# Key and query stacks of the attention scores: high and low halves kept in one tile, six DMAs for a group in place of nine

### What does this kernel compute?

```python
q = (x @ Wq + bq).reshape(B, S, N_HEAD, HEAD_DIM).transpose(0, 2, 1, 3)
k = (x @ Wk + bk).reshape(B, S, N_HEAD, HEAD_DIM).transpose(0, 2, 1, 3)
...
scores = jnp.einsum('bhqd,bhkd->bhqk', q / math.sqrt(HEAD_DIM), k)
scores = scores + attention_bias
scores = jnp.where(src_mask, -jnp.inf, scores.astype(jnp.float32))
probs = jax.nn.softmax(scores, axis=-1).astype(v.dtype)
```

### Which lines change?

The high and low halves of q become the two halves of one tile QX of 1024 columns, those of k of one tile KX. A group's stack is then built by six DMAs: one that writes each high row of q twice in a row, one for the low rows of q, and for each of the two heads one that writes the high and the low row of each feature of k to neighbouring partitions, and one that writes the high rows again. The rows of the stack stand in another order, the same for q and k. In Ks the columns of a head now lie together (head, unit, key) where they lay (unit, head, key), so a DMA writes 512 columns in one piece where it wrote two pieces of 256, and the matmul reads two pieces of 256 columns that lie 512 apart where it read 512 in one piece. The table of ticks is the same.

```diff
-        QU, QH, KU, KH, CX = ({x: sb(f"{n}{x}", [128, 512]) for x in (1, 3)} for n in ("QU", "QH", "KU", "KH", "CX"))
+        QX, KX = ({x: sb(f"{n}{x}", [128, 1024]) for x in (1, 3)} for n in ("QX", "KX"))
+        QH, KH = ({x: t[x][:, 0:512] for x in (1, 3)} for t in (QX, KX))
+        QU, KU = ({x: t[x][:, 512:1024] for x in (1, 3)} for t in (QX, KX))
+        CX = {x: sb(f"CX{x}", [128, 512]) for x in (1, 3)}
...
         def stack_done(D):
-            return 144 * (D // 4 + 1)
+            return 96 * (D // 4 + 1)
...
                         r = slice(32 * j, 32 * j + 32)
-                        for c, src in enumerate((QH[x], QU[x], QH[x])):
-                            S.op.dma_start(Qb[32 * c:32 * c + 32, :], src[r, :]).then_inc(d_st[J % 2], 16)
-                        for c, src in enumerate((KH[x], KH[x], KU[x])):
-                            for h in range(2):
-                                p, s = 32 * c + 16 * h, 32 * j + 16 * h
-                                S.op.dma_start(q3(Kb)[p:p + 16, :, 256 * h:256 * h + 256],
-                                               q3(src[:, :])[s:s + 16, :, :]).then_inc(d_st[J % 2], 16)
+                        S.op.dma_start(Qb[0:64, :], QX[x][r, 0:512].unsqueeze(1).broadcast_to([32, 2, 512])).then_inc(d_st[J % 2], 16)
+                        S.op.dma_start(Qb[64:96, :], QX[x][r, 512:1024]).then_inc(d_st[J % 2], 16)
+                        for h in range(2):
+                            s = slice(32 * j + 16 * h, 32 * j + 16 * h + 16)
+                            S.op.dma_start(Kb[32 * h:32 * h + 32, 512 * h:512 * h + 512],
+                                           KX[x][s, :].rearrange("p (b n) -> p b n", b=2)).then_inc(d_st[J % 2], 16)
+                            S.op.dma_start(Kb[64 + 16 * h:80 + 16 * h, 512 * h:512 * h + 512],
+                                           KX[x][s, 0:512]).then_inc(d_st[J % 2], 16)
...
-                        k2 = Ks[i][0:96, et * 512:et * 512 + 512].rearrange("p (h k) -> p h k", h=2)
+                        k2 = v2(Ks[i])[0:96, :, et * 256:et * 256 + 256]
```

### Where does the old version spend its time?

The page is one execution under the profiler, slowest core; times in us unless marked ns, Lnnn a source line. Parts: engine busy times, 40 slices in busy tenths (PEclk is TensorE's granted clock), DMA queues, the critical chain, the costliest instruction groups (busy, mean ns, idle before and its releaser), DMA issues.

```text
span 2637.3 us, 57930 instructions
## 1 busy us (share of the span) xinstructions
PE 2468.8 (94%) x19136; PEld 2005.4 (76%) x19136; DVE 1991.6 (76%) x7387; ACT 2110.4 (80%) x4694; POOL 1539.3 (58%) x1487
## 2 busy tenths in 40 slices
PE   6877999999999999999999999999999999999887
PEld 5655777778778777877787778778777877877775
DVE  6676777778787778878777877877787878777643
ACT  2556888888888888888888888888888888887864
POOL 2456665555666656566665656766565566655321
PEclk7898999999999999999999999999999999999998
DMA  5433444334344433334443333444433334443211
GB/s 202 122 113 99 121 115 120 108 95 112 105 123 119 119 108 107 104 102 125 123 117 105 108 105 102 124 122 117 118 109 93 108 113 127 118 118 94 60 29 33
DMA packets 178537, 287.67 MB, mean 109 GB/s; under 512 B 46080, under 2 KB 99328, under 8 KB 177984
## 3 DMA queue, kind: packets, MB, share of 16 engines
q1 hardware_dynamic: 178240, 283.97, 38.2%
HBM read 174.64 MB, written 8.45 MB: 69 GB/s over the span
## 4 chain that ended last, share of the span: by engine, by line
PE 66%; SPq 12%; POOL 6%; DMA 5%; DVE 5%; ACT 4%; issue 2%; POOLq 0%; DVEq 0%; ACTq 0%
PE bank L1526 17%; PE bank L1448 13%; PE bank L1549 9%; SPq L493 7%; PE bank L1564 6%; PE bank L1508 6%; PE bank L1539 6%; DMA Ks<-KU 4%; SPq L489 4%; POOL QU L561 2%; PE bank L1515 2%; PE bank L1702 2%; PE bank L1460 2%; ACT PB L1250 1%; PE bank L1574 1%
## 5 line engine op out<-in xcount | busy, mean ns | idle before, releaser
L1250 ACT ACTIVATE PB<-PB,mx 128x256 f32<-128x256 f32 (+1 forms) x2048 | 841.2, 474 | 46.7 <-DVE mx L1007 45.7
L576 POOL TENSOR_TENSOR BT<-BT,MN 128x1024 f32<-128x1024 f32 x256 | 556.7, 2185 | 130.7 <-DMA BT<-in_bias 130.0
L1549 PE MATMUL bank<-ident,PB 128*128 128x128 f32 x3584 | 483.1, 274 | 6.2 <-ACT PT L1255 2.6
L1007 DVE CUSTOM_DVE_ANT_0 PB<-bank,BT 128x256 f32<-128x256 f32 x1024 | 373.3, 420 | 131.9 <-PE bank L1539 126.2
L1549 PEld LDWEIGHTS bank<-ident,PB 128*128 128x128 f32 x3584 | 420.9, 141 | 57.6 <-ACT PB L1250 9.7
L1539 PE MATMUL bank<-Ks,Qs 96*128 96x512 f32 (+1 forms) x1024 | 362.5, 431 | 60.9 <-DMA Ks<-KU 53.3
L1448 PE MATMUL bank<-TN,WS_w 128*128 128x256 f16 x3072 | 381.1, 274 | 40.6 <-ACT BB L1276 22.2
L1014 DVE COPY PT<-bank 128x512 f32<-128x512 f32 (+1 forms) x512 | 316.0, 617 | 84.1 <-PE bank L1549 80.7
L1448 PEld LDWEIGHTS bank<-TN,WS_w 128*128 128x128 f16 x3072 | 286.5, 98 | 117.4 <-ACT BB L1276 38.2
L1007 DVE CUSTOM_DVE_ANT_0 PB<-bank,caus 128x128 f32<-128x128 f32 (+1 forms) x1024 | 303.4, 352 | 85.8 <-PE bank L1539 85.5
L1255 ACT ACTIVATE PT<-bank 128x512 f32<-128x512 f32 (+1 forms) x512 | 272.2, 532 | 85.3 <-PE bank L1549 84.8
(11 more groups left out here) (285 smaller groups left out, 4661.3 us busy)
## 6 DMA issues: line engine op xcount, KB each, us to landing
BT<-in_bias SPq DMA_DIRECT2D x256, 512.0 KB, 4.4
Qs<-QH SPq DMA_DIRECT2D x512, 64.0 KB, 2.4
Ks<-KH SPq DMA_DIRECT2D x1024, 32.0 KB, 2.0
Qs<-QU SPq DMA_DIRECT2D x256, 64.0 KB, 2.5
Ks<-KU SPq DMA_DIRECT2D x512, 32.0 KB, 2.0
XT<-in_xT SPq DMA_DIRECT2D x32, 256.0 KB, 5.4
X<-in_x SPq DMA_DIRECT2D x32, 256.0 KB, 2.8
AB<-ada_rows SPq DMA_DIRECT2D x32, 256.0 KB, 3.6
```

The lines of the kernel that those rows point to most:

```text
L576: G.op.tensor_tensor(v2(BT[k % 4]), v2(BT[k % 4]), MN[:, :].unsqueeze(1).broadcast_to([128, 2, 512]), ALU.add).then_inc(g_bt, 1)
L1007: V.op.tensor_tensor_reduce(PB[(2 * D + q) % 6][:, h * 256:h * 256 + w], bS[q][:, h * w:h * w + w], plus, -1.0, 3.0e38, ALU.add, ALU.min, ...
L1250: S.op.activation(o, o, ACT.Exp, scale=-1.0, bias=mx[u.layer][:, c:c + 1]).then_inc(a_exp, 1)
L1549: last = T.op.transpose(bP[h][:, c * 128:c * 128 + 128], PB[(2 * u.D + q) % 6][:, h * 256 + k * 128:h * 256 + k * 128 + 128], ident[:, :])
```

### How fast was the old version?

| what | value |
|---|---|
| median of 3 runs | 2640.79 us |
| profiled execution, its own time | 2638.59 us |
| its span | 2637.3 us |
| TensorE matmul (PE) busy | 2468.8 us, 94% |
| ScalarE (ACT) busy | 2110.4 us, 80% |
| VectorE (DVE) busy | 1991.6 us, 76% |
| GpSimd (POOL) busy | 1539.3 us, 58% |
| DMA engines, mean | 109 GB/s |
| mean granted TensorE clock | 0.979 of full speed |
| DMA packets | 178,537, of 287.67 MB |

### What did the forecast say?

TensorE, 94% busy, was taken to bound the kernel; of 45 us of key-stack stalls won, two thirds, 30 us, were kept: 2640.8 - 30 = 2611 us, range 2590 to 2632.

### Did it help?

Faster: a run takes 2.4% less time than it did.

The changed kernel takes 2577.49 us (median of 4 runs, 2576.85 to 2578.72), against 2640.26 us for the kernel before beside it: a ratio of 0.9761, 95% interval 0.974 to 0.9783. That is 62.8 us less, outside the range that was given (2590 to 2632) and about twice the 30 us that were forecast. The profiled execution's span went from 2637.3 to 2575.5 us, 61.8 us less.

The account below looks back on a forecast made before the run.

Parts of the forecast that it names:

- TensorE bounds the kernel, and the wait for the key stack is the largest idle time that the change can reach: TensorE busy 2468.8 of 2637.3 us, 94%; of 168.5 us without a matmul, the largest single wait is 53.3 us in 58 stalls.
- The stack is ready 1.5 to 1.9 us sooner: On the stack's DMA queue, first issue to landing goes from 7.1 us with nine DMAs to 5.2 to 5.6 with six.
- 45 of the 53.3 us of stalls go: In TensorE's wait for the key stack, 58 stalls with mean 0.92 us: most vanish, the longest shrink, 45 us go.
- Part comes back, two thirds are kept, 30 us: A TensorE that arrives sooner finds ScalarE's or VectorE's data not ready in places, so 30 us of the 45 are kept.
- The change can win no more than idle time: On TensorE, matmul count and columns stay the same, so the gain is limited to the 168.5 us without a matmul.
- The strongest way to a slower end: Gapped keys cost each of 1,024 matmuls a tenth of a microsecond, 102 us less 45 won: about 2698 us; slower 0.05.

### Why was the prediction right in direction and too small by half?

The main cause of the gain is that a group's stack is issued by six DMAs instead of nine on one queue, where every issue takes about 0.6 us, so that the stack lands before TensorE asks for it. Of the 58 stalls before, 45 were for a stack whose issues had begun only when GpSimd's split of q was done; the nine issues then stood between that split and the matmul. With six, TensorE's wait for the key stack fell from 53.3 to 4.6 us. With nine DMAs put back, in the new layout, the wait was 64.3 us and the time 2652.5 us, against 2577.5 us for the change and 2637.3 us for the kernel before on the same chip; its issues also took longer, 6.08 us for a group against 5.74. With six DMAs but the old column order and rows of 1 KB the time was 2572.2 us: the length of the rows, the number of packets and the gap in the matmul's keys carry no part of the gain that the intervals can tell.

Point by point:

- *TensorE bounds the kernel, and the wait for the key stack is the largest idle time that the change can reach.* This held. That wait ended, and the span fell by somewhat more than it.
- *The stack is ready 1.5 to 1.9 us sooner.* This held: the issues of a group shrank by 1.96 us in the median (5.74 to 3.78), and from the first issue to the last landing the median went from 7.42 to 5.55 us, 1.9 us less.
- *45 of the 53.3 us of stalls go.* It was 48.7 us, close. The lengths of the single stalls would have given it too: 1.88 us off each of the 58 leaves 6.1 us in 6 stalls, and 4.6 us in 3 were measured.
- *Part comes back, two thirds are kept, 30 us.* This is the step that failed. Nothing came back: TensorE's idle time other than for the key stack was 115.2 us before and 115.3 us after, and between the first and the 26th finished sample 32.5 and 33.1 us. The discount of a third, 15 us, had no row behind it. VectorE and ScalarE had been busy for 76% and 80% of the span before; ScalarE's busy time stayed (2110.4 and 2110.1 us) and VectorE's fell by 14.3 us. That this room is why nothing came back is likely, but not shown.
- *The change can win no more than idle time.* This failed too. The sum left out 13.3 us by which TensorE's busy time for the same matmuls fell. With the 15 us of the discount and 3.7 us more of stalls this makes 32 of the 33.5 us between the forecast of 2611 us and the measured time. Two parts of the 13.3 us can be told apart. Between the first and the 26th sample, at full granted clock before and after, busy time fell by 8.5 us while 41 stalls went. Over six kernels it follows the number of stalls: 1840.0 to 1841.0 us with none, 1845.0 with 16, 1849.5 with 41, 1850.6 with 50, which is 0.20 to 0.28 us for each stall. In the trace before, a score matmul of 256 columns adds 148 ns of busy time where another matmul runs ahead of it and 386 ns behind a stall: there it finds no earlier one to overlap with. So a stall of this kernel costs its idle time and some 0.2 us beside. The Trainium skill, in "TensorE: Matmul & The Clock Gate", section "Single matmul latency", gives a matmul at full clock a fixed part of 166 ns (398 cycles at 2.4 GHz) besides its columns, stated for bf16; the score matmuls are fp32r, and the 0.20 to 0.28 us read here are of that size, though above it. That this fixed part is what each stall exposes is argued from the sizes, not shown.
- Behind the 26th sample the granted clock was 0.97 of 2.4 GHz in the mean before, with four pieces at the level of 1.2 GHz, 24 us in all, and 1.00 after (0.995, with one such piece of 3.5 us). Three of the four began within a wait for the key stack of 2.1 to 3.8 us. In the same stretch busy time fell by 6.1 us, though 22 more matmuls lay in it, while the wait for the key stack fell from 14.4 to 1.9 us. The kernel with three small DMAs in front of each stack lies between in all three: 0.98, 336.3 us busy against 337.8 and 331.7, and 11.0 us of wait. Fewer long stalls and a full clock go together in the traces; no kernel changed the clock by itself, so that the one brings the other isn't shown.
- *The strongest way to a slower end, a matmul that reads its keys with a gap being slower.* It did not happen. The score matmuls took 443 ns each for 512 columns against 445 before, and 443 ns also in the kernel with six DMAs that reads them in one piece, whose time was no shorter than the intervals can tell.

Rows 1 KB or 2 KB long made no difference for these transfers inside the core's own memory. The Trainium skill, in "DMA: Bandwidth & Descriptors", section "Why small descriptors are slow (HBM only)", says that transfers within SBUF do not suffer from small descriptors; 2572.2 us with 166,244 packets against 2577.5 us with 141,667 agrees.

Adding three small issues tells when an issue costs: in front of each stack they made 2605.1 us, behind it 2582.6 us. The queue was occupied about equally long in both (issues of 1562 and 1579 us in all). So what is paid for, beyond some 5 us that the intervals can't tell from nothing, are issues between a stack's release and its last landing: 1.5 us more of them cost 28 us of time, and from there to the nine DMAs of the kernel before (0.4 us more, 2637.3 us on the same chip) it is another 32 us.

That the last step is so steep agrees with the lengths of the stalls. With the small issues in front, a stack had landed 6.92 us after the first of them was issued (median), 0.50 us sooner than the 7.42 before. Most of the 58 stalls were short, and 0.50 us off each of them leaves 29.0 us in 32 stalls, an estimate; 25.4 us in 27 were measured. So this half microsecond already takes half of the wait, and some 0.2 us of busy time with each stall that ends. The kernels differ in layout and DMA size too, so this is arithmetic on one trace and not a test.

### What carries over to other kernels?

Where one queue builds a buffer from many small on-chip DMAs, count the issues between the release of the buffer and its last landing and multiply by the time of one issue. If an engine waits for that landing, packing sources so that one DMA does the work of two can be worth it even when the bytes stay the same, and issues that nobody waits for belong behind the others. Take the gain from the list of single stalls: each goes whole if it is shorter than the time won, and loses only that time if it is longer. Don't discount the sum without a row that shows who would stall next; here, with TensorE at 94% and the engines beside it near 80%, nothing came back. Ask whether a removed stall of TensorE also saves busy time (0.2 us each here), and look at the granted clock in stretches that are thinly filled.

### What did the runs show of the hardware that was not expected?

- An issue on the sync engine's queue took 0.59 us for 32, 64 and 128 KB alike, but three issues of 8 KB to HBM took 1.5 us together, and two of 32 KB with 8 source rows of keys 1.47 us, while one of 512 KB from HBM for a bias tile took 0.44 us in the median: the price is not one constant, and it does not follow the bytes.
- Each TensorE stall went with some 0.2 us of additional busy time at full granted clock (50 stalls, 10 us), so busy time, as the profile gives it, is not independent of waiting.
- A matmul over 96 partitions whose moving operand is two pieces of 256 columns, 512 apart, took as long as one over 512 in a row (443 ns, against 443 and 445).
